# Graph attention on one core: each group's gathers wait until the rows of the group before have landed

### What is the reference?

```python
Qh = (h @ WQ).reshape(N, H, D)          # N = 6250, H = 8, D = 16
Kh = (h @ WK).reshape(N, H, D)
Vh = (h @ WV).reshape(N, H, D)
Eh = (edge_attr @ WE).reshape(-1, H, D)
score = jnp.einsum('ehd,ehd,ehd->eh', Kh[src], Qh[dst], Eh) * inv_sqrt_d
score = jnp.exp(jnp.clip(score, -5.0, 5.0))
msg = Vh[src] * score[:, :, None]
wV = jax.ops.segment_sum(msg, dst, num_segments=N)
Z = jax.ops.segment_sum(score, dst, num_segments=N)
h_out = wV / (Z[:, :, None] + 1e-06)
...
x = _layernorm(x + h_out, axis=-1)
```

### Which lines change?

Before it issues the four gathers of group g, GpSimd now also waits until all four gathers of group g-1 have added their 16 to that buffer's semaphore, that is, until all 512 rows of group g-1 have landed. Nothing else differs.

```diff
                 pool.wait_ge(idx_in[u], b * 16 + 16)
                 if past(g, RINGS):
                     pool.wait_ge(msg_ok, g - RINGS + 1)
+                if past(g, 1):
+                    pool.wait_ge(kv_in[(g - 1) % RINGS], ((g - 1) // RINGS + 1) * TILES * 16)
                 pool.sem_inc(go, 1)
                 for t in range(TILES):
                     nc.gpsimd.indirect_dma_start(
```

### Where does the old version spend its time?

One profiled execution on the slowest core, in us unless ns is written; L12 is line 12 of the kernel. 1 busy time (PEld: TensorE's weight loads), 2 busy tenths in 40 slices (PEclk: granted clock), 3 DMA queues, 4 the chain that ended last, 5 costly groups with the idle time before them and its releaser, 6 DMA issues.

```text
span 3065.9 us, 50000 instructions
## 1 busy us (share of the span) xinstructions
PE 2141.2 (70%) x14786; PEld 1877.8 (61%) x14787; DVE 1494.1 (49%) x3785; ACT 1333.5 (43%) x3270; POOL 1540.6 (50%) x1628
## 2 busy tenths in 40 slices
PE   6576767767766776676767677667767677777765
PEld 5465666666665666566666566656666666666655
DVE  4444444554454444544445444454444444444446
ACT  2444444444444444444444444444444444444443
POOL 3355554555545554555555555455554555445551
PEclk8678777777777777877777877777777777777777
DMA  7533333433333433334333333333433333333431
GB/s 218 151 111 108 112 109 107 112 110 108 109 109 108 113 112 106 109 109 112 108 109 108 110 112 110 107 108 107 115 108 107 110 112 112 108 109 107 115 108 52
DMA packets 223039, 342.94 MB, mean 112 GB/s; under 512 B 92096, under 2 KB 117672, under 8 KB 222779
## 3 DMA queue, kind: packets, MB, share of 16 engines
q0 software_dynamic: 77376, 211.39, 23.8%
q1 hardware_dynamic: 144827, 128.08, 15.6%
q10 hardware_dynamic: 576, 0.26, 0.0%
HBM read 325.24 MB, written 9.60 MB: 109 GB/s over the span
## 4 chain that ended last, share of the span: by engine, by line
another core or an unknown queue 36%; DVE 22%; PE 16%; issue 16%; DVEq 8%; ACT 1%; DMA 0%; SPq 0%
PE psW L580 13%; DVE msg L923 7%; DVEq L246 5%; DVE acc L940 5%; DVE prod L906 3%; DVE score L911 2%; DVEq L940 2%; PE psE L546 1%; DVE prod L901 1%; PE psE L499 1%; DVE newton L978 1%; DVEq L937 1%; PE psH L556 1%; ACT hot L713 1%
## 5 line engine op out<-in xcount | busy, mean ns | idle before, releaser
L436 POOL DMA_INDIRECT kv<-kv_table,src_idx x1612 | 1532.0, 950 | 1468.3 <-issue 1440.0
L580 PE MATMUL psW<-msg,hot 128*128 128x136 f32 x3224 | 650.6, 362 | 313.0 <-DVE msg L923 312.9
L546 PE MATMUL psE<-w_e,attrT 128*128 128x128 f32 x3224 | 599.9, 314 | 276.4 <-issue 274.3
L580 PEld LDWEIGHTS psW<-msg,hot 128*128 128x128 f32 x3224 | 558.5, 253 | 359.0 <-DVE msg L923 359.0
L940 DVE TENSOR_TENSOR acc<-psW,acc 64x136 f32 x806 | 239.1, 297 | 968.6 <-remote 781.9
L546 PEld LDWEIGHTS psE<-w_e,attrT 128*128 128x128 f32 x3224 | 509.4, 226 | 274.7 <-issue 273.1
L726 ACT ACTIVATE attrT<-psT 128x512 f32<-128x512 f32 x403 | 240.0, 595 | 988.2 <-remote 969.0
L901 DVE TENSOR_TENSOR prod<-kv,psE 128x512 f32<-128x512 f32 x403 | 275.5, 684 | 505.3 <-remote 253.6
L713 ACT ACTIVATE hot<-iota,local 128x128 f32 x1612 | 508.7, 386 | 2.4 <-issue 1.9
L569 PE MATMUL psQ<-Qp,hotT 128*128 x4836 | 424.2, 243 | 108.8 <-issue 106.9
L569 PEld LDWEIGHTS psQ<-Qp,hotT 128*128 128x128 bf16 x4836 | 363.9, 111 | 207.0 <-issue 200.0
(11 more groups left out here) (94 smaller groups left out, 362.8 us busy)
## 6 DMA issues: line engine op xcount, KB each, us to landing
attr<-in_edge_attr_dram SPq DMA_DIRECT2D x403, 256.0 KB
kv<-kv_table,src_idx POOLq DMA_INDIRECT x1612
src_idx<-in_src_dram SPq DMA_DIRECT2D x403, 2.0 KB, 2.5
kv_table<-kv SPq DMA_DIRECT2D x12, 512.0 KB, 3.7
Qp<-Qp SPq DMA_DIRECT2D x23, 192.0 KB
hot<-in_x_dram SPq DMA_DIRECT2D x12, 256.0 KB, 4.4
xT<-in_x_dram SPq DMA_DIRECT2D x8, 384.0 KB
out_dram<-xT SPq DMA_DIRECT2D x45, 64.0 KB
```

The source lines that it names most:

```text
L436: nc.gpsimd.indirect_dma_start(out=kv[:, u, t, :], out_offset=None, in_=kv_table, in_offset=bass.IndirectOffsetOnAxis(ap=src_idx[:, u, t:t ...
L546: last = nc.tensor.matmul(psE[:, u % 2, t * P:(t + 1) * P], attrT[:, u % 2, t * P:(t + 1) * P], w_e[:, :], start=True, stop=True)
L580: last = nc.tensor.matmul(psW[:, u % 2, 0:MW], hot[:, g % HOTS, t, :], msg[:, g % MSGS, t, :], start=(t == 0), stop=(t == TILES - 1))
```

### How fast was the old version?

| | |
|---|---|
| time, median of 3 | 3070.37 us (3070.26 to 3073.49) |
| profiled execution, its own time | 3067.77 us |
| its span | 3065.9 us |
| busy: PE / PEld / DVE / ACT / POOL | 70% / 61% / 49% / 43% / 50% |
| mean granted TensorE clock | 0.779 |
| chain that ended last | another core or an unknown queue 36%, DVE 22%, PE 16%, issue 16% |

### What happened to the run time?

Run time went up by 1.6%.

The changed kernel takes 3121.03 us (median of 8 runs, 3116.55 to 3125.73) against 3070.84 us for the kernel before in the same runs: a ratio of 1.0164, 95% interval 1.0153 to 1.0175, 1.6% slower. Its profiled execution took 3126.14 us with a span of 3124.3 us, 58.4 us more than before.

What follows compares the result with a forecast made beforehand. GpSimd's serial loop of issue, landing and wake-up was to bound the kernel: 53 us of start, 403 x 7.05 = 2841, some 25 for the last steps, 5 between span and time: 2924, say 2925 us, range 2800 to 3170.

Steps and rivals of the forecast that it cites:

- GpSimd's serial loop will set the pace: GpSimd's gather issue: with the run-ahead used up, four gathers, a landing and a wake-up set the period, 6.2 to 7.7 us.
- The compute steps, no longer held behind a burst of two groups of gathers, will keep up: Compute engines, standing still in each burst's second half before, keep GpSimd's pace; later steps without gathers are 3.4 us apart.
- A period of 7.05 us per group, by estimate: GpSimd's period per group: 3.75 issue + 2.1 to 3.1 landing + 0.3 to 0.8 wake-up; 403 x 7.05 = 2841 us.
- Break-even: GpSimd's period per group at which the change neither gains nor loses, put near 7.4 us.
- The moment at which the compute engines go on marks a landing: ScalarE going on 3.1 us after a burst's last gather began, 2.1 at the end, was taken as rows landing.
- The feared case: Long landings with attribute loads in between: 7.65 us per group, GpSimd alone 3083 us, kernel 3166 us; 0.37 for slower overall.

### Why was the prediction wrong: the loop was named, its length was not?

The main cause of the measured outcome, 3070.84 to 3121.03 us (ratio 1.0164, interval 1.0153 to 1.0175): since the change GpSimd works in a serial loop of 7.57 us per group of edges, and before it a group took 7.36 us. The chain that ended last is that loop almost alone (GpSimd 37%, landings 35%, GpSimd's issue and wake-up 23%). The extra 402 x 0.201 = 81 us are partly given back at the end, where no run-ahead is left to work off (25 us).

- **GpSimd's serial loop will set the pace.** Right. With GpSimd waiting for only three of the four gathers, all else alike, the kernel took 2728.79 us, 0.898 (0.897 to 0.900) of the kernel before; with the wait moved one group further back, where it is nearly always met in time, 3085.58 us against 3088.59 before on that chip.
- **The compute steps, no longer held behind a burst of two groups of gathers, will keep up.** Right. ScalarE's and VectorE's waits for late signals of TensorE fell from about 2000 us, summed over both, to 34. Without gathers after the first eight groups the kernel took 1998.41 us, some 4.6 us a group, and with as many bytes moved by plain loads 2069.0 us, some 4.8: the kernel before lost at most some 2.6 to 2.8 of its 7.36 us in each group to this hold, the lower clock that came with it included. The change removed the hold and put almost the same time, and a little more, on GpSimd: that is why a large change of the schedule moved the time by only 1.6%.
- **A period of 7.05 us per group, by estimate.** This is the step that failed, and with it the sign. The sum was three intervals of 1.25 us, a landing of 2.1 to 3.1 us and GpSimd's wake-up of 0.3 to 0.8 us. The intervals are 3.75 us in the median, as taken. In an undisturbed group of the kernel after, the landing takes 2.74 us, inside its range, and the wake-up 0.87 us, above its whole range: 3.75 + 2.74 + 0.87 = 7.36 us. The mean of all groups is 7.57, 0.21 us more: some gathers take GpSimd up to 1.42 us in place of 0.95, some rows land later. The middles of the ranges, 2.6 and 0.55, give 6.90 us, and 7.05 allows 0.15 us more, for which no reason was given. Held against these the misses are 0.14 + 0.32 + 0.06 = 0.52 us a group, times 403 some 210 us: 2925 becomes 3135, close to the 3121 measured. The wake-up is the largest of them.
- **The margin was misjudged.** Break-even had been put near 7.4 us, inside the range of 6.2 to 7.7, and GpSimd's wake-up stood in the trace of before with 0.78 us, the time from the end of VectorE's messages to the first gather. It was made the top of a range that reached down to 0.3. With 0.78 us and the longer landing of 3.1 the period is 7.63 us, which is nearer to the 7.57 measured, though with a landing too long and a wake-up too short.
- **The moment at which the compute engines go on marks a landing.** Wrong, by the runs. The landing of 2.1 to 3.1 us was read from that moment. A pause of about 1.45 us after each group, which ends before the group's last rows have landed, lets the engines go on as well (2651.72 us). That the measured 2.74 us lies inside the range is luck.
- **The feared case** (landings at the long end, attribute loads in between, 7.65 us a group) was near what happened in size, not in its reason: the landing took 2.74 us, and the rest came from the wake-up and from slower single groups. No run here tests the attribute loads. Its time, 3166 us, came out 1.4% too high.

That the hold is not the price of bytes was shown by moving as many rows per group with plain loads issued by ScalarE: 2069.0 us with 325.24 MB read, as with the gathers. That it ends with a break in the stream of gathers, and not only with the landing of a whole group, was shown by a pause of about 1.45 us after each group with no wait for rows: 2651.72 us against 3088.59 on the same chip. What the hold is, is seen in the semaphores' updates. In the kernel before, 197 of the 403 updates by which TensorE tells ScalarE that the attributes are turned come 2.8 to 6.3 us after TensorE's row for them; with plain loads all 403 come within 0.02 us.

What in the chip holds TensorE while GpSimd issues gathers without a break was not settled. It is not separated either whether the pause in issuing ends the hold, or the smaller number of gathers under way that comes with it (by estimate two or three in a stream of one per 1.25 us that land after 2.74 us, and one when the pause ends). The Trainium skill says of TensorE's rows that their end is estimated from the size of the instruction ("Perfetto Trace Analysis", section "Tensor Engine Instruction (MATMUL, LD_WEIGHTS)"). No run here shows how that end is made. So these rows alone cannot tell a product that ended late from a signal that came late.

On the landing: the 2.74 us from a gather's start are 0.95 us of GpSimd's issue and 1.8 us more. The Trainium skill ("DMA: Bandwidth & Descriptors", section "Anatomy of one DMA — SWDGE (gpsimd) path") gives a DMA on this path a fixed cost of about 2.0 us for setup and completion, most of it the receipt of the write. The trace agrees with a cost of that order, with the issue and the movement of 128 KB in its 2.74 us.

### What carries over to other kernels?

A wait that serialises a producer with its own landing costs the whole round trip, landing and wake-up (here 2.74 + 0.87 us per group), as soon as the producer becomes the pace; take both from the nearest rows at their measured size, not at the middle of a range, when break-even is close. When a profile puts waits down to a release that comes from nowhere, see first whose semaphore it is and how long before its update that engine's row ended; then look at what else runs in just those stretches, and test it by taking that away or by breaking it up. The cure need not be a wait on data: a pause of 1.45 us after four gathers took 14% off this kernel, while the wait for all four cost 1.6%.

### What did the hardware show that was not expected?

While GpSimd issues gathers without a break, TensorE's signals come late and the engines that wait for them stand still, though nothing waits for the rows. It is plainest at the start, where the first 32 gathers of the kernel before run without a break from 52.9 to 94.0 us. ScalarE's copies of TensorE's products (line 685) in the timeline of the kernel before, with the products for the copy at 95.03 us:

```profile
59.20 0.60 ACT L685 ACTIVATE Qp<-psW 128x512 bf16<-128x512 f32 x1 [0.28 <-issue]
...
63.27 0.60 ACT L685 ACTIVATE Qp<-psW 128x512 bf16<-128x512 f32 x1 [2.96 <-PE psW L508]
...
68.33 0.60 ACT L685 ACTIVATE Qp<-psW 128x512 bf16<-128x512 f32 x1 [3.94 <-remote]
...
77.50 0.60 ACT L685 ACTIVATE Qp<-psW 128x512 bf16<-128x512 f32 x1 [8.06 <-remote]
...
78.87 2.08 PE L508 MATMUL psW<-hot,xT 128*128 128x128 f32 x8 [7.10 <-issue]
...
95.03 0.60 ACT L685 ACTIVATE Qp<-psW 128x512 bf16<-128x512 f32 x1 [16.41 <-remote]
...
116.39 0.69 DVE L901 TENSOR_TENSOR prod<-kv,psE 128x512 f32<-128x512 f32 x1
```

The same copies in the kernel after, where GpSimd pauses after each group (line 687):

```profile
61.02 0.60 ACT L687 ACTIVATE Qp<-psW 128x512 bf16<-128x512 f32 x1 [0.28 <-PE psW L510]
...
66.60 0.60 ACT L687 ACTIVATE Qp<-psW 128x512 bf16<-128x512 f32 x1 [0.28 <-PE psW L510]
...
69.39 0.60 ACT L687 ACTIVATE Qp<-psW 128x512 bf16<-128x512 f32 x1 [1.68 <-PE psW L510]
...
87.17 0.69 DVE L903 TENSOR_TENSOR prod<-kv,psE 128x512 f32<-128x512 f32 x1
```

Before, the copies are on time for the first 6 us of the stream. Then they wait 3, 4, 8 and 16 us, and that of 95.03 us comes 1.0 us after the end of the last gather, 14.1 us after TensorE's row for it has ended (78.87 + 2.08 = 80.95). After, none waits more than 1.7 us, and the first step starts at 87.17 in place of 116.39 us, 29 us sooner. In the run on another chip in which only the first eight groups are gathered, again 32 gathers in a row, these waits are 3, 6, 11 and 14 us and the first step starts at 118.81 us; behind the stream, none of TensorE's 403 updates for turned attributes is late. TensorE's granted clock, which changes between 1.2 and 2.4 GHz, was higher in the mean where TensorE was held less: 0.779 of full speed before, 0.867 after, 0.983 with gathers for the first eight groups alone.
